# One row group per tile of a quad for the near rows, the spread one-hots and the first layer, with features padded to 32 columns

### What is the reference?

```python
def ssp(v): return jax.nn.softplus(v) - jnp.log(2.0)

# block 1: idx_i = src, idx_j = dst
h    = x @ W_in + b_in
Wij  = (ssp(f_ij @ Wf1 + bf1) @ Wf2 + bf2) * rcut_ij[:, None]
agg  = segment_sum(h[idx_j] * Wij, idx_i)
x    = layernorm(x + ssp(agg @ Wo1 + bo1) @ Wo2 + bo2)

# block 2: two SAGE layers
mean = segment_sum(x[src], dst) / maximum(count(dst), 1)
h    = relu(mean @ Wl.T + bl + x @ Wr.T)       # twice, then
x    = layernorm(x + h)
```

### Which lines change?

The four tiles of a quad go to four groups of 32 partitions. The rows of edge weights and of window positions are loaded by eight DMAs for two steps instead of two, each to the 32 partitions of its tile (the weights from a copy in DRAM), so that `spread` is one operation of 128 partitions by 128 elements instead of 32 by 512. The windows of `h` go to the same groups. ScalarE copies the features into 32 columns per tile (`pad_features`), one product transposes all four tiles, and one copy of 128 by 128 takes the result out instead of 20 by 512. The first layer takes each tile from its own group, without the row of ones: the bias goes into ScalarE's first function and VectorE's last operation. In `small_layers` each first-layer product and each near product of a quad now waits for the one before it to have ended (`z1_ready`, `rows_psum`). The copy of the key column goes from VectorE to ScalarE.

```diff
-    AT_NEAR = slice(NEAR, 2 * NEAR)
+    GROUP = [slice(g * NEAR, (g + 1) * NEAR) for g in range(4)]
+    AT_TILE = [GROUP[(j + 1) % 4] for j in range(4)]
...
-        spread = early[:, 0:1024].rearrange("p (b e) -> p b e", b=2)
-        f_sb = early[:, 1024:1664].rearrange("p (u k) -> p u k", u=U)
+        spread = early[:, 0:2 * P].rearrange("p (b e) -> p b e", b=2)
+        f_sb = early[:, 2 * P:2 * P + U * 4 * K].rearrange("p (u k) -> p u k", u=U)
+        f_pad = early[:, 2 * P + U * 4 * K:4 * P + U * 4 * K].rearrange("p (b e) -> p b e", b=2)
+        fT4 = early[:, 1664:1664 + 2 * P].rearrange("p (b e) -> p b e", b=2)
...
+            for g in range(1, 4):
+                sp.dma_start(wf1[g * NEAR:g * NEAR + K, :], Wf1).then_inc(s["w_loads"], 16)
+            sp.dma_start(bf1c[:, :], bf1.rearrange("(f a) -> f a", a=1), allow_slow_non_contiguous=True).then_inc(s["w_loads"], 16)
...
-            sp.dma_start(rel_dram.rearrange("(s t e) -> t s e", t=P, e=P), te(rel_bf)).then_inc(s["rel_stored"], 16)
+            sp.dma_start(rel_dram.rearrange("(s t e) -> t s e", t=P, e=P), te(rel_bf)).then_inc(s["edge_rows_stored"], 16)
+            sp.wait_ge(s["te_loads"], 16 * (6 + SL))
+            sp.dma_start(weight_dram.rearrange("(s t e) -> t s e", t=P, e=P), te(ew_te)).then_inc(s["edge_rows_stored"], 16)
...
-                    row = rel_dram[bass.ds(q * 4 * P, 8 * P)].rearrange("(a e) -> a e", a=1).broadcast_to([NEAR, 8 * P])
-                    sp.dma_start(rel_row[AT_NEAR, u % 4:u % 4 + 2, :].rearrange("p a e -> p (a e)"), row
-                                 ).then_inc(s[f"edge_rows_loaded{u // 2 % 2}"], 16)
-                    n = 4 * P + RESTQ if isinstance(q, int) and q == FULLQ - 1 else 8 * P
-                    row = edge_weight[bass.ds(q * 4 * P, n)].rearrange("(a e) -> a e", a=1).broadcast_to([NEAR, n])
-                    sp.dma_start(weight_row[AT_NEAR, u % 4:u % 4 + 2, :].rearrange("p a e -> p (a e)")[:, 0:n], row
-                                 ).then_inc(s[f"edge_rows_loaded{u // 2 % 2}"], 16)
+                    for place, table in ((rel_row, rel_dram), (weight_row, weight_dram)):
+                        tiles = table[bass.ds(q * 4 * P, 8 * P)].rearrange("(a t e) -> t a e", t=4, e=P)
+                        for j in range(4):
+                            sp.dma_start(place[AT_TILE[j], u % 4:u % 4 + 2, :], tiles[j:j + 1].broadcast_to([NEAR, 2, P])
+                                         ).then_inc(s[f"edge_rows_loaded{u // 2 % 2}"], 16)
                 firsts = load_firsts(sp, regs, q)
                 if later(q, U):
-                    sp.wait_ge(s["rows_psum"], q - U + 1)
+                    sp.wait_ge(s["rows_psum"], 4 * (q - U + 1))
                 sp.sem_inc(s["loads_begun"], 1)
                 for j in range(4):
-                    sp.dma_start(ring[AT_NEAR, u, j, :], h_dram[bass.ds(firsts[j], NEAR), :]).then_inc(windows_loaded[u], 16)
+                    sp.dma_start(ring[AT_TILE[j], u, 0, :], h_dram[bass.ds(firsts[j], NEAR), :]).then_inc(windows_loaded[u], 16)
...
+            def pad_features(k, v, q):
+
+                act.wait_ge(f_loaded[v // 2], 16 * (k + 1))
+                if later(q, 2):
+                    act.wait_ge(s["ft_ready"], q - 1)
+                nc.scalar.copy(f_pad[:, v % 2, :].rearrange("p (a k) -> p a k", a=4)[:, :, 0:K],
+                               f_sb[:, v, :].rearrange("p (a k) -> p a k", a=4)).then_inc(s["pad_ready"], 1)
+
+            def features4(i, u):
+
+                c = back(i, u, 0)
+                if c:
+                    _, _, q = c
+                    act.wait_ge(s["ft_ready"], q + 1)
+                    if later(q, 2):
+                        act.wait_ge(s["z1_ready"], 4 * (q - 1))
+                    nc.scalar.copy(fT4[:, u % 2, :], ps[:, 0, 0:P]).then_inc(s["ft_copied"], 1)
+
             def softplus(i, u, path):
 
                 c = back(i, u, 1)
                 if c:
                     _, v, q = c
                     z, t = ps[:, Z1[path][v % 2], :], soft[:, v % 2, :]
-                    act.wait_ge(s["z1_ready"], q + 1)
+                    act.wait_ge(s["z1_ready"], 4 * (q + 1) if path == "ordered" else q + 1)
                     if later(q, 2):
                         act.wait_ge(s["ssp_done"], q - 1)
-                    nc.scalar.activation(t, z, ACT.Relu, bias=cap_col[:, :], scale=-1.0).then_inc(s["soft_done"], 1)
+                    cap = cap_bf1 if path == "ordered" else cap_col
+                    nc.scalar.activation(t, z, ACT.Relu, bias=cap[:, :], scale=-1.0).then_inc(s["soft_done"], 1)
...
+                c = back(i, u, 3)
+                if c:
+                    k, v, q = c
+                    if later(q, 4):
+                        scattered(act, k, v, 1)
+                    nc.scalar.copy(msg[:, v % 4, :, F:F + 1], src_lo[:, bass.ds(4 * q, 4)].unsqueeze(2)).then_inc(s["tail_ready"], 1)
                 keep_part(0)
-                features(i, u)
+                features4(i, u)
+                nq = i * U + u + 1
+                if not isinstance(nq, int) or nq < Q:
+                    pad_features(i + (u + 1) // U, (u + 1) % U, nq)
...
-                    nc.vector.scalar_tensor_tensor(act_s[:, v % 2, :], ps[:, Z1[path][v % 2], :], -LOG2, soft[:, v % 2, :],
+                    shift = bf1_log2[:, :] if path == "ordered" else -LOG2
+                    nc.vector.scalar_tensor_tensor(act_s[:, v % 2, :], ps[:, Z1[path][v % 2], :], shift, soft[:, v % 2, :],
                                                    ALU.add, ALU.max).then_inc(s["ssp_done"], 1)
...
-                    nc.vector.tensor_tensor(msg[:, v % 4, :, 0:F], windows(ps[:, Z2["ordered"][v % 2], :]), rows[:, v % 4], ALU.mult)
-                    nc.vector.tensor_copy(msg[:, v % 4, :, F:F + 1], src_lo[:, bass.ds(4 * q, 4)].unsqueeze(2)).then_inc(s["x_ready"], 1)
+                    nc.vector.tensor_tensor(msg[:, v % 4, :, 0:F], windows(ps[:, Z2["ordered"][v % 2], :]), rows[:, v % 4],
+                                            ALU.mult).then_inc(s["x_ready"], 1)
                 c = back(i, u, 1)
                 if c:
                     k, v, q = c
-                    dve.wait_ge(s[f"edge_rows_loaded{v // 2 % 2}"], 32 * (2 * k + v // 4 + 1))
+                    dve.wait_ge(s[f"edge_rows_loaded{v // 2 % 2}"], 128 * (2 * k + v // 4 + 1))
                     if later(q, 2):
-                        dve.wait_ge(s["rows_psum"], q - 1)
-                    nc.vector.scalar_tensor_tensor(spread[AT_NEAR, v % 2, :], rel_row[AT_NEAR, v % 4, :], near_col[AT_NEAR, :],
-                                                   weight_row[AT_NEAR, v % 4, :], ALU.is_equal, ALU.mult).then_inc(s["spread_ready"], 1)
+                        dve.wait_ge(s["rows_psum"], 4 * (q - 1))
+                    nc.vector.scalar_tensor_tensor(spread[:, v % 2, :], rel_row[:, v % 4, :], near_col[:, :],
+                                                   weight_row[:, v % 4, :], ALU.is_equal, ALU.mult).then_inc(s["spread_ready"], 1)
...
+            def features4(i, u):
+
+                c = back(i, u, 0)
+                if c:
+                    k, v, q = c
+                    pe.wait_ge(s["pad_ready"], q + 1)
+                    if later(q, 1):
+                        pe.wait_ge(s["ft_copied"], q)
+                    nc.tensor.transpose(ps[:, 0, 0:P], f_pad[:, v % 2, :], ident[:, :]).then_inc(s["ft_ready"], 1)
+
             def small_layers(i, u):
 
                 z, r = back(i, u, 1), back(i, u, 2)
                 if z:
-                    _, zv, q = z
-                    pe.wait_ge(s["ft_copied"], q + 1)
-                    if later(q, 1):
-                        pe.wait_ge(s["ssp_done"], q)
+                    _, zv, zq = z
+                    pe.wait_ge(s["ft_copied"], zq + 1)
+                    if later(zq, 1):
+                        pe.wait_ge(s["ssp_done"], zq)
                 if r:
                     k, v, q = r
                     pe.wait_ge(s["spread_ready"], q + 1)
...
                 for a in range(4):
                     cols = slice(a * P, (a + 1) * P)
                     if z:
-                        first = nc.tensor.matmul(ps[:, Z1["ordered"][zv % 2], cols], wf1[:, :], fT[:, zv % 2, cols], start=True, stop=True)
-                        if a == 3:
-                            first.then_inc(s["z1_ready"], 1)
+                        part = ps[:, Z1["ordered"][zv % 2], :].rearrange("f (p a) -> f a p", a=4)[:, a, :]
+                        own = slice(a * NEAR, a * NEAR + K)
+                        if a:
+                            pe.wait_ge(s["z1_ready"], 4 * zq + a)
+                        nc.tensor.matmul(part, wf1[own, :], fT4[own, zv % 2, :], start=True, stop=True).then_inc(s["z1_ready"], 1)
                     if r:
                         nc.tensor.matmul(ps[:, Z2["ordered"][v % 2], cols], ones3[:, :], brow[:, 1, a, :], start=a == 0, stop=False,
```

(55 more changed lines are left out.)

### Where does the old version spend its time?

The page is one execution under the profiler, slowest core; times in us unless marked ns, Lnnn a source line. Parts: engine busy times, 40 slices in busy tenths (PEclk is TensorE's granted clock), DMA queues, the critical chain, the costliest instruction groups (busy, mean ns, idle before and its releaser), DMA issues.

```text
span 2514.8 us, 60924 instructions
## 1 busy us (share of the span) xinstructions
PE 2041.1 (81%) x19505; PEld 1791.8 (71%) x19505; DVE 1623.7 (65%) x4221; ACT 958.4 (38%) x1452; POOL 1496.3 (60%) x1470
## 2 busy tenths in 40 slices
PE   4687777777777777898876878769999987999993
PEld 2466666666666666776766877758999876999983
DVE  8798999999899988999984555642222242222226
ACT  1377777777777778555550111130000012000000
POOL 0076666666666667777771000147777767777762
PEclk9888888888888899778787989889999998999996
DMA  8334444444444444333326555525666642666651
GB/s 269 106 123 144 136 146 146 140 142 144 147 139 143 148 143 148 88 85 85 86 76 234 213 209 188 190 106 168 218 219 219 216 163 84 219 220 218 216 162 53
DMA packets 184616, 396.15 MB, mean 158 GB/s; under 512 B 75367, under 2 KB 105669, under 8 KB 178239
## 3 DMA queue, kind: packets, MB, share of 16 engines
q1 hardware_dynamic: 139455, 300.74, 36.8%
q0 software_dynamic: 45056, 94.07, 11.8%
HBM read 257.42 MB, written 137.20 MB: 157 GB/s over the span
## 4 chain that ended last, share of the span: by engine, by line
PE 57%; DVE 16%; issue 11%; ACT 10%; POOL 4%; DMA 1%; DVEq 1%; ACTq 0%; POOLq 0%; SPq 0%
PE ps L1801 19%; PE ps L1881 8%; PE ps L1648 6%; PE ps L1785 4%; PE ps L1740 4%; PE ps L1678 3%; ACT middle L869 3%; PE ps L1626 3%; ACT middle L867 2%; ACT root L889 2%; PE ps L1654 2%; POOL ring L756 2%; DVE ring L1413 2%; DVE aggT L1140 1%; DVE early L1314 1%
## 5 line engine op out<-in xcount | busy, mean ns | idle before, releaser
L720 POOL DMA_INDIRECT m_dram<-early,add_idx x832 | 872.8, 1049 | 455.3 <-issue 434.0
L1801 PE MATMUL ps<-middle,early 128*128 128x256 bf16 x4998 | 572.5, 274 | 0.0
L1801 PEld LDWEIGHTS ps<-middle,early 128*128 128x128 bf16 x4998 | 493.4, 101 | 55.9
L1371 DVE TENSOR_TENSOR aggT<-ps,aggT 128x32 f32 x576 | 110.4, 192 | 468.9 <-PE ps L1785 408.8
L1648 PE MATMUL ps<-early,wf 21*128 21x128 f32 x1664 | 276.8, 313 | 113.7 <-DVE middle L1241 49.4
L1648 PEld LDWEIGHTS ps<-early,wf 21*128 21x128 f32 x1664 | 234.7, 214 | 171.2 <-issue 133.8
L756 POOL DMA_INDIRECT ring<-x_dram,idx_stage x288 | 272.5, 946 | 87.6 <-issue 83.3
L756 POOL DMA_INDIRECT ring<-h_dram,idx_stage x288 | 272.1, 945 | 87.6 <-issue 84.3
L1678 PE MATMUL ps<-wf,middle 128*128 128x128 f32 x1664 | 281.9, 324 | 0.0
L1654 PE MATMUL ps<-ring,early 32*128 32x128 f32 x1664 | 279.8, 315 | 0.0
L1678 PEld LDWEIGHTS ps<-wf,middle 128*128 128x128 f32 x1664 | 251.3, 231 | 16.1 <-issue 5.8
(11 more groups left out here) (224 smaller groups left out, 3602.4 us busy)
## 6 DMA issues: line engine op xcount, KB each, us to landing
middle<-a_dram SPq DMA_DIRECT2D x102, 768.0 KB
a_dram<-root SPq DMA_DIRECT2D x119, 448.0 KB
root<-m_dram SPq DMA_DIRECT2D x33, 1254.0 KB, 5.6
middle<-a_dram SPq DMA_DIRECT2D x34, 832.0 KB
aggT<-m_dram SPq DMA_DIRECT2D x16, 1254.0 KB, 5.6
ring<-h_dram SPq DMA_DIRECT2D x832, 16.0 KB
m_dram<-early,add_idx POOLq DMA_INDIRECT x832
early<-in_edge_weight SPq DMA_DIRECT2D x103, 128.0 KB
```

Source lines behind the costliest of these rows:

```text
L720: nc.gpsimd.indirect_dma_start(out=m_dram[:, :], out_offset=bass.IndirectOffsetOnAxis(ap=add_idx[:, v, j:j + 1], axis=0), in_=msg[:, v % 4 ...
L1801: ins = nc.tensor.matmul(ps[:, 1 - u // 4, 0:SPAN], xs[:, k, w, :], a_ring[:, w, :], start=w == 0 and k == 0, stop=w == NW - 1 and k == 2)
```

### What were the times without the change?

| what | value |
|---|---|
| time, median of 3 (lowest to highest) | 2521.17 us (2512.82 to 2522.47) |
| profiled execution: its own time, its span | 2516.55 us, 2514.8 us |
| mean granted TensorE clock, share of full | 0.892 |
| busy over the span: PE, DVE, ACT, POOL | 81%, 65%, 38%, 60% |
| 500 to 750 us (steps with adjacency): PE, DVE, ACT, POOL busy; clock | 191.79, 228.67, 187.22, 169.73 of 250 us; 0.88 |
| 1100 to 1250 us (steps that count): PE, DVE, ACT, POOL busy; clock | 127.19, 141.03, 84.12, 116.77 of 150 us; 0.79 |
| POOL instructions from 1100 to 1250 us (four of a step) | 110 |

### What did the forecast say?

The prediction took the loop through ScalarE's functions and TensorE's serial waiting products to bound block 1. Adjacency steps added 14 us and counting steps 13 us, about 27 us slower: 2545 us, range 2420 to 2610 us.

### Faster or slower?

Change in run time: +5.0%.

The changed kernel takes 2639.95 us (median of four runs, 2636.53 to 2657.8; a fifth took 2646.33) against 2518.65 us for the kernel before (four runs): a ratio of 1.050, 95% interval 1.0455 to 1.0545, some 121 us slower. The profiled execution took 2657.8 us with a span of 2655.9 us, and its mean granted clock was 0.827 instead of 0.892.

The account below looks back on a forecast made before the run.

Parts of the forecast that it names:

- VectorE loses 0.67 us of a step and stops setting the pace: Block 1 steps: one-hot falls from 743 to about 230 ns and the 160 ns key copy leaves, 0.67 us off VectorE.
- Four products that wait take about 2.1 us at the upper clock and 3.5 us at the lower: First-layer and near products of a quad: each waits for the last, about 2.1 us at full clock, perhaps 3.5 lower.
- The loop at either clock, 5.9 and 7.5 us: Adjacency steps: ScalarE 3.0, adjacency 0.61, transpose 0.15, products 2.1, about 5.9 us at full clock; perhaps 7.5 lower.
- The sum: Block 1: 14 us from 144 adjacency steps and 13 us from 64 counting steps, about 27 us slower.
- adjacency steps about 0.1 us longer: The 144 adjacency steps of block 1: each about 0.1 us longer, 14 us in all.
- counting steps 0.2 us: The 64 counting steps of block 1: loop about 5.2 us at full clock, some 0.2 us longer on average, 13 us.
- Handing on in about 0.35 us: Waiting products in block 1: loops stay under VectorE's new pace, gaining about 112 us, near 2410 us; faster had 0.40.
- the 5.4 us to which adjacency steps were to fall: Adjacency steps of block 1: about 5.4 us from 6.09 after VectorE's saving, if nothing else took over.

### Why the prediction came out on the right side but too small

The forecast was 2545 us, 27 us slower, in a range of 2420 to 2610 us; the kernel took 2639.95 us, 121 us slower. The main cause is the waits between the first-layer products of a quad: put alone into the kernel before, they made it 2647.35 us against 2519.67 us, a ratio of 1.0494 (1.0474 to 1.0515). They delay the softplus, which starts only when the fourth product has ended: at the upper clock 2.15 us after the weight load of the first instead of 1.19, and that stretch lies on the loop from ScalarE's functions through its copy and TensorE's adjacency products back to the next first-layer products. In the changed kernel a lower clock of TensorE took away what the rest of the change saved. No run takes the waits alone out of the changed kernel; with its first layer put back in the old form, without waits between its products, it took 2509.52 us.

- **VectorE loses 0.67 us of a step and stops setting the pace: right in kind, 0.1 us too much.** I put the new one-hot at 230 ns; it took 342, so that 743 - 342 + 160 ns, 0.56 us, left VectorE. Its busy time fell from 228.67 to 192.61 of 250 us, and it then waited for others.
- **Four products that wait take about 2.1 us at the upper clock and 3.5 us at the lower: right.** From the first of them to the softplus were 2.11 and 3.37 us. They start 0.54 us apart at the upper clock. The waits are part of this change for a reason that the Trainium skill states: in "TensorEngine Tiling (Array Packing)", section "Restrictions and Gotchas", different row tiles must not write one PSUM bank at the same time, and software has to order them. No run here shows what happens without that order; what it costs is shown, 0.54 us from product to product against 0.225 us before (two records of an fp32 product, each about 0.11 us behind the last).
- **The loop at either clock, 5.9 and 7.5 us: right.** In the chain that ended last, one step with the clock up but for its first products took 5.97 us, one at the lower clock 7.75 us.
- **The sum, "adjacency steps about 0.1 us longer" and counting steps 0.2 us: this step failed, above all in the share of time that TensorE spends at the lower clock.** I kept the clock of before, 0.88 and 0.79; it was 0.77 to 0.79 and 0.65. With two levels, 1 and 0.5 of 2.4 GHz, a mean of 0.88 is 24% of the time at the lower one and 0.77 is 46%. Eight adjacency steps of the changed kernel in which the clock was 0.90 took 49.93 us, 6.24 each; before, eight at 0.89 took 48.69 us, 6.09 each. So at the old clock the forecast of 0.1 us was nearly right: it is 0.15. At a clock of 0.69 eight such steps took 56.78 us, 7.10 each, and the mean was 6.65 us: the fallen clock added about 0.4 us. In the counting steps the term of 0.2 us was too small by itself: eight steps at nearly the same clock (0.64 and 0.63; one stretch of each kernel) took 47.29 us before and 51.40 us after, 0.5 us more each, and with the lower clock the mean went from 5.45 to 6.25 us. By the means the block grows by 144 x 0.56 + 64 x 0.8, about 132 us, of the 141 us by which the two profiled executions differ (2657.8 and 2516.55 us).
- **Why the clock fell.** The waits put alone into the old kernel left it at 0.86 to 0.87 in the adjacency stretch (0.83 to 0.84 with those of the first layer alone) and raised it in the counting steps from 0.79 to 0.88 (0.83); in the changed kernel it was 0.77 to 0.79 and 0.65. The change also takes three of four transposes from TensorE. Putting three idle transposes back raised the clock to between 0.81 and 0.87, and to 0.77 in the counting steps, and left the time where it was (2630.9 us), though at a clock of 0.90 eight steps with them took 52.06 instead of 49.93 us. So the transposes saved were given back as a lower clock. That the number of products is what the clock follows is shown for this pair of kernels only.
- **Why the waits alone cost as much as the change.** At a clock of 0.90 a step of the old kernel with all the waits took 6.53 us and one of the changed kernel 6.24: the rest of the change does save 0.3 us of a step, and the lower clock takes that away.
- **Handing on in about 0.35 us, the way to a faster kernel, did not come:** 0.54 us from start to start were measured at the upper clock. Nor did the rows show the 5.4 us to which adjacency steps were to fall if nothing else took over: GpSimd's four scatters are busy for 4 x 477.0 / 459 = 4.16 us of a step, but with the idle time that the profile ascribes to no wait they fill 4 x (477.0 + 205.5) / 459 = 5.95 us. With the first layer put back in the changed kernel, 469 scatters in 700 us make a step of 5.97 us; what held it there is not shown.
- **What I had not seen: the two chains differ.** I wrote of the first-layer and near products as one chain. With the near products' waits alone the old kernel took 2565.11 us, a ratio of 1.0181 (1.0164 to 1.0198), and not 2647.35. In the changed kernel with its first layer put back, 2509.52 us, the fourth first-layer product goes out ahead of the last near wait and the softplus starts after 1.67 us; the ratio is 1.0003 (0.9964 to 1.0042), so what else the near half changes, above all the shorter one-hot, pays for its waits. With the near part put back instead it took 2663.64 us.
- **The many small loads, which I left out of the sum, were rightly left out:** alone they cost 0.15 to 0.34%, about 6 us.
- **Also left out: the padding copy waits for the features.** From 250 to 950 us it waited 27.0 us, at 27 of 105 copies. No run separates this from the rest of the first layer's half; the waits alone cost as much without any padding.

### What carries over to other kernels?

Spreading small products over row groups saved nothing here, where they write one PSUM bank and wait for one another: count the start-to-start time with the wait (0.54 us here against 0.225 us) and ask which other engine waits for the last of the chain. A sum by durations at the clock of before holds only if the clock stays what it was; where a change takes products away from TensorE or puts waits between them, work the sum out at both clocks and let the range cover more than one share of the lower. In this case fewer products lowered the clock, and the waits alone lowered it a little in one stretch and raised it in another (0.79 to 0.88). Steps of one trace that ran at different clocks tell what the clock costs. When a change has two halves, run each alone: here one half cost all of it and the other was free on balance.

### What did the runs show of the hardware?

TensorE can look 89% busy and still be at the lower clock nearly all the time: with second-layer products of 128 rows put between the waiting products of 32 rows, the clock was 0.54 in a stretch with 223.32 of 250 us busy, and the kernel took 3207.77 us. Products of the two shapes started one after the other, 0.73 and 0.72 us apart, with next to nothing hidden. The Trainium skill says in "TensorEngine Tiling (Array Packing)", section "Key Properties", that a change of the tiling mode drains the engine; this timeline, with those 0.73 and 0.72 us, does not speak against it, but no run separates a drain from weight loads and products that merely stand in line.

Three products more in a step cost no time (2630.9 us with them, 2639.95 us without), because the granted clock rose from between 0.77 and 0.79 to between 0.81 and 0.87 in the adjacency steps; where the clock was 0.90 in both kernels, they cost 0.27 us of a step (52.06 and 49.93 us for eight).
